# An attention kernel's opening reordered: identity products first, the sine's sign in ScalarE's copies, the second context's normalisation inside unit 0

**Trace summary.** One profiled execution on the slowest core, in us unless ns is written; L12 is line 12 of the kernel. 1 busy time (PEld: TensorE's weight loads), 2 busy tenths in 40 slices (PEclk: granted clock), 3 DMA queues, 4 the chain that ended last, 5 costly groups with the idle time before them and its releaser, 6 DMA issues.

```text
span 769.5 us, 11797 instructions; the slowest of 8 cores (766.8 to 769.5 us)
## 1 busy us (share of the span) xinstructions
PE 729.4 (95%) x4288; PEld 583.0 (76%) x4288; DVE 558.4 (73%) x1099; ACT 407.8 (53%) x715; POOL 227.9 (30%) x256
## 2 busy tenths in 40 slices
PE   2798999999999999999999999999999999999997
PEld 1466788888888888888888888888776366678844
DVE  4678899889969989986997997778466653335323
ACT  3456567775856776675677666575412414221331
POOL 2453244334324334332434433334600100001000
PEclk9998999999999999999999999999999999999999
DMA  8410010020020001002002000006099972899710
GB/s 238 154 56 0 1 56 8 2 62 8 1 62 1 8 8 56 8 8 56 8 0 63 6 3 8 1 9 168 7 284 281 311 217 66 266 280 308 242 56 4
DMA packets 56377, 65.10 MB, mean 85 GB/s; under 512 B 14760, under 2 KB 47992, under 8 KB 56320
## 3 DMA queue, kind: packets, MB, share of 16 engines
q1 hardware_dynamic: 56320, 64.36, 28.1%
HBM read 64.22 MB, written 0.10 MB: 84 GB/s over the span
## 4 chain that ended last, share of the span: by engine, by line
PE 73%; DVE 14%; issue 7%; DMA 2%; ACT 2%; POOL 1%; POOLq 0%; DVEq 0%; SPq 0%; ACTq 0%
PE ps L218 13%; PE ps L220 12%; PE ps L219 12%; PE ps L813 12%; PE ps L1699 3%; PE ps L1722 3%; DVE kcos L605 2%; DVE room L588 2%; PE ps L859 2%; PE ps L162 2%; PE ps L782 2%; PE ps L869 2%; DVE ksin L607 2%; DVE p_lo L624 2%; DVE clipped L616 1%
## 5 line engine op out<-in xcount | busy, mean ns | idle before, releaser
L448 POOL TENSOR_TENSOR keys<-kcos,ksin 128x512 f32<-128x512 f32 x128 | 164.2, 1283 | 306.0 <-DVE ksin L607 306.0
L517 ACT ACTIVATE p_hi<-clipped 128x512 fp32r<-128x512 f32 x128 | 81.3, 635 | 166.8 <-DVE clipped L616 166.8
L813 PEld LDWEIGHTS ps<-qblk,keys 128*128 128x128 f32 x1024 | 133.3, 192 | 14.3 <-POOL keys L448 2.7
L813 PE MATMUL ps<-qblk,keys 128*128 128x128 f32 x1024 | 136.7, 277 | 1.9 <-POOL keys L448 1.8
L616 DVE TENSOR_SCALAR clipped<-ps 128x512 f32<-128x512 f32 x128 | 87.6, 685 | 40.8 <-PE ps L813 40.1
L218 PE MATMUL ps<-zT_hi,wk_hi 128*128 128x512 f32 x256 | 112.7, 440 | 0.3 <-DVE kcos L605 0.2
L218 PE MATMUL ps<-p_hi,z_hi 128*128 128x512 f32 x256 | 102.2, 399 | 5.0 <-DVE p_lo L624 2.7
L605 DVE SCALAR_TENSOR_TENSOR kcos<-ps,kbias,cosT 128x512 f32<-128x512 f32 x128 | 94.9, 741 | 8.3 <-ACT ksin L509 8.0
L219 PE MATMUL ps<-zT_lo,wk_hi 128*128 128x512 f32 x256 | 100.5, 393 | 0.0
L220 PE MATMUL ps<-p_hi,z_lo 128*128 128x512 f32 x256 | 100.5, 392 | 0.0
L220 PE MATMUL ps<-zT_hi,wk_lo 128*128 128x512 f32 x256 | 100.4, 392 | 0.0
(11 more groups left out here) (334 smaller groups left out, 974.8 us busy)
## 6 DMA issues: line engine op xcount, KB each, us to landing
columns<-in_ctx_T SPq DMA_DIRECT2D x8, 1024.0 KB, 10.4
context<-in_ctx SPq DMA_DIRECT2D x8, 1024.0 KB, 13.8
e_up<-in_L_ffn_W SPq DMA_DIRECT2D x8, 1024.0 KB, 15.7
e_down<-in_L_ffn_W SPq DMA_DIRECT2D x8, 1024.0 KB, 15.2
room<-in_ctx SPq DMA_DIRECT2D x7, 1024.0 KB, 6.8
e_up<-in_L_ffn_w SPq DMA_DIRECT2D x8, 512.0 KB, 9.5
e_down<-in_L_ffn_w SPq DMA_DIRECT2D x8, 512.0 KB, 13.1
spiral_w<-in_L_attn_w SPq DMA_DIRECT2D x2, 1024.0 KB, 10.5
```

What stands on the lines that cost most here:

```text
L448: nc.gpsimd.tensor_tensor(out=keys[u % 2][:, t % HALF, (t // HALF) * HS:(t // HALF + 1) * HS], in0=kcos[t % 2][:], in1=ksin[t % 2][:], op= ...
L517: nc.scalar.activation(p_hi[n % NH][:], clipped[n % 2][:], ACT.Exp, scale=DH ** -0.5)
L813: last = nc.tensor.matmul(score_ps[t % 2][:, j * P:(j + 1) * P], keys[u % 2][:, j, t * P:(t + 1) * P], qblk[u % 2][:, j].rearrange("p a n ...
```

**Old kernel.**

| | us |
|---|---|
| time before, median of 3 runs (lowest to highest) | 771.59 (770.61 to 771.97) |
| profiled execution, its own time | 771.27 |
| span of its slowest core, 1 (all cores 766.8 to 769.5) | 769.5 |
| TensorE products busy | 729.4 (95%) |
| VectorE busy | 558.4 (73%) |
| ScalarE busy | 407.8 (53%) |
| GpSimd busy | 227.9 (30%) |
| TensorE's longest wait after its first product, 24.15 to 29.17, for VectorE's low part of a transposed block (line 640) | 4.9 |
| its next longest, 64.7 to 67.4, for the low part of the first probabilities (line 624) | 2.7 |

**Task.**

```
lat = layer_norm(latents, ln_lat_g, ln_lat_b)
ctx = layer_norm(context, ln_ctx_g, ln_ctx_b)
q = (lat @ Wq).reshape(b, n, HEADS, DHEAD).transpose(0, 2, 1, 3)
kv = ctx @ Wkv
k, v = jnp.split(kv, 2, axis=-1)
k = apply_rope(k, cos, sin)        # [x1*cos - x2*sin, x2*cos + x1*sin]
attn = clip(einsum('bhnd,bhsd->bhns', q, k) * DHEAD ** -0.5, -11, 11)
out = einsum('bhns,bhsd->bhnd', softmax(attn), v)
return out.reshape(b, n, INNER) @ Wo + bo
```

**Modification.** The prologue has a new START. VectorE normalises context 0 in two halves and splits the key weights in two parts at entries of the list, and no longer all at its head; ScalarE and GpSimd round and split context 0 at entries too. The key bias is copied by ScalarE, straight from PSUM and with the sign, and not by VectorE in three copies; the sign of the sine's first half goes into ScalarE's swap copy, and the product that negated sinT is gone. Context 1 is normalised in steps 0, 2 and 3 of unit 0. The rounding of a context moves from steps 1 and 3 of even units to 3 and 5. The first row of wv is scaled after the exponentials of step 1. TensorE makes 34 identity products ahead of its first transposes, and 20 and not 26 in the fifth layer.

```diff
--- before.py
+++ after.py
@@ -365,9 +365,11 @@
 
 
 
-    START = (("q", 0), ("q", 1), ("kbias", 0), ("turn", (0, 0)), ("q", 2), ("turn", (0, 1)), ("q", 3), ("key", 0), ("turn", (1, 0)), ("key", 1),
-             ("key", 2), ("q", 4), ("turn", (1, 1)), ("key", 3), ("kbias", 1), ("key", 4), ("q", 5), ("key", 5), ("stats", 0),
-             ("q", 6), ("key", 6), ("stats", 1), ("q", 7), ("key", 7), ("vbias", 0), ("key", 8), ("norm", 0), ("key", 9), ("norm", 1))
+    START = (("q", 0), ("q", 1), ("q", 2), ("znorm", 0), ("round", 0), ("wklo", 0), ("turn", (0, 0)), ("keepq", 0), ("kbias", 0), ("wklo", 1),
+             ("turn", (0, 1)), ("znorm", 1), ("q", 3), ("keep", 0), ("keepq", 1), ("key", 0), ("round", 1), ("turn", (1, 0)), ("key", 1), ("keepq", 2), ("key", 2), ("keepq", 3),
+             ("q", 4), ("keepq", 4), ("turn", (1, 1)), ("key", 3), ("kbias", 1), ("keep", 1), ("key", 4), ("q", 5), ("keepq", 5), ("key", 5), ("stats", 0),
+             ("q", 6), ("keepq", 6), ("key", 6), ("stats", 1), ("q", 7), ("keepq", 7), ("key", 7), ("vbias", 0), ("key", 8), ("key", 9))
+    FIRST_NORM_AT, ROUND_AT = {0: slice(0, 4), 2: slice(4, 6), 3: slice(6, 8)}, (3, 5)
 
     def sync(sp, load_next):
         sp.dma_start(c.cols[:], A["cols"]).then_inc(cols_loaded, 16)
@@ -449,11 +451,11 @@
                                     in0=kcos[t % 2][:], in1=ksin[t % 2][:], op=ALU.add).then_inc(key_ready, 1)
 
         context_root(0)
-        for hf in range(2):
-            pool.wait_ge(z_rounded, hf + 1)
-            nc.gpsimd.tensor_tensor(out=z_lo[0][:, halves(hf), 1:], in0=raw[:, halves(hf), 1:],
-                                    in1=z_hi[0][:, halves(hf), 1:].bitcast(F32), op=ALU.subtract).then_inc(z_split, 1)
         for part, i in START:
+            if part == "round":
+                pool.wait_ge(z_rounded, i + 1)
+                nc.gpsimd.tensor_tensor(out=z_lo[0][:, halves(i), 1:], in0=raw[:, halves(i), 1:],
+                                        in1=z_hi[0][:, halves(i), 1:].bitcast(F32), op=ALU.subtract).then_inc(z_split, 1)
             if part == "key":
                 add_key(i // ST, i % ST)
                 if i == HALF:
@@ -505,7 +507,7 @@
             act.wait_ge(key_mm, n + 1)
             if n >= 2:
                 act.wait_ge(key_ready, n - 1)
-            nc.scalar.copy(ksin[t % 2][0:64], keys_ps[t % 2][64:128])
+            nc.scalar.activation(ksin[t % 2][0:64], keys_ps[t % 2][64:128], ACT.Copy, scale=-1.0)
             nc.scalar.copy(ksin[t % 2][64:128], keys_ps[t % 2][0:64]).then_inc(key_swapped, 1)
 
         def exponentials(u, t):
@@ -529,25 +531,35 @@
                 nc.scalar.copy(mix[:, k, (u // 2) % 2, 8 * (u % 2):8 * (u % 2) + 8, :],
                                mix_ps[k].rearrange("p (h n) -> p h n", h=8)).then_inc(mix_copied, 1)
 
-        for hf in range(2):
-            round_context(0, hf)
+        def keep_key_bias(half):
+            at = slice(HALF * half, HALF * (half + 1))
+            act.wait_ge(kbias_mm, half + 1)
+            nc.scalar.copy(kbias[:, at], tail_ps[:, at])
+            nc.scalar.activation(kbias_swap[0:64, at], tail_ps[64:128, at], ACT.Copy, scale=-1.0)
+            nc.scalar.copy(kbias_swap[64:128, at], tail_ps[0:64, at]).then_inc(kbias_ready, 1)
+
         for part, i in START:
-            if part == "q":
+            if part == "round":
+                round_context(0, i)
+            if part == "keep":
+                keep_key_bias(i)
+            if part == "keepq":
                 act.wait_ge(q_mm, i + 1)
                 nc.scalar.copy(q[:, i].rearrange("p b n -> p (b n)"), q_ps[i % 4]).then_inc(q_act, 1)
             if part == "turn":
                 keep_turned(0, *i)
             if part == "key":
                 swap_key(i // ST, i % ST)
-        act.wait_ge(wvo_loaded, 32)
-        nc.scalar.activation(first_row, wv[0:1, 0, :], ACT.Copy, scale=c.col("L0_xattn_ln_ctx_g")[0:1]).then_inc(row_ready, 1)
         for u in range(UNITS):
             for t in range(ST):
                 if t == 1 and u > 0:
                     copy_mix(u - 1)
                 exponentials(u, t)
-                if u % 2 == 0 and t in (1, 3) and u // 2 + 1 < B:
-                    round_context(u // 2 + 1, t // 2)
+                if (u, t) == (0, 1):
+                    act.wait_ge(wvo_loaded, 32)
+                    nc.scalar.activation(first_row, wv[0:1, 0, :], ACT.Copy, scale=c.col("L0_xattn_ln_ctx_g")[0:1]).then_inc(row_ready, 1)
+                if u % 2 == 0 and t in ROUND_AT and u // 2 + 1 < B:
+                    round_context(u // 2 + 1, ROUND_AT.index(t))
                 group = turn_group(u, t)
                 if group and t < ST - 1:
                     keep_turned(*group)
@@ -673,15 +685,6 @@
             nc.vector.scalar_tensor_tensor(out=wk_lo[:, k, :], in0=wk[:, k, :], scalar=c.col("L0_xattn_ln_ctx_g", k),
                                            in1=wk_hi[:, k, :].bitcast(F32), op0=ALU.mult, op1=ALU.subtract).then_inc(wk_split, 1)
 
-        def keep_key_bias(half):
-            at = slice(HALF * half, HALF * (half + 1))
-            dve.wait_ge(kbias_mm, half + 1)
-            step.link(nc.vector.tensor_copy(kbias[:, at], tail_ps[:, at]))
-            nc.vector.tensor_copy(kbias_swap[0:64, at], kbias[64:128, at])
-            step.link(nc.vector.tensor_copy(kbias_swap[64:128, at], kbias[0:64, at]))
-            dve.sem_inc(kbias_ready, 1)
-
-
         for t in range(TT):
             last = nc.vector.bn_stats(lat_work.stats[:, t, :], x[:, t, :])
         step.link(last)
@@ -696,23 +699,21 @@
         last.then_inc(lat_ready, 1)
         for hf in range(2):
             context_stats(0, hf)
-        for hf in range(2):
-            context_norm(0, halves(hf))
-        for hf in range(2):
-            split_key_weights(hf)
-        dve.wait_ge(late_loaded, 48)
-        step.link(nc.vector.tensor_scalar(sinT[0:64], sinT[0:64], -1.0, None, ALU.mult))
         for part, i in START:
+            if part == "znorm":
+                context_norm(0, halves(i))
+            if part == "wklo":
+                split_key_weights(i)
             if part == "turn":
                 turned_rests(0, *i)
             if part == "key":
+                if i == 0:
+                    dve.wait_ge(late_loaded, 48)
+                if i % ST == 0:
+                    dve.wait_ge(kbias_ready, i // ST + 1)
                 key_products(i // ST, i % ST)
-            if part == "kbias":
-                keep_key_bias(i)
             if part == "stats":
                 context_stats(1, i)
-            if part == "norm":
-                context_norm(1, halves(i))
         dve.wait_ge(c.consts_loaded, 80)
         for u in range(UNITS):
             for t in range(ST):
@@ -725,8 +726,10 @@
                 if (u, t) == (0, 2):
                     dve.wait_ge(vbias_mm, 2)
                     nc.vector.tensor_copy(vbias[:], tail_ps[:, 0:NPAIR]).then_inc(vbias_ready, 1)
-                if u % 2 == 0 and t in (1, 3) and u // 2 + 1 < B:
-                    context_rests(u // 2 + 1, t // 2)
+                if u == 0 and t in FIRST_NORM_AT:
+                    context_norm(1, FIRST_NORM_AT[t])
+                if u % 2 == 0 and t in ROUND_AT and u // 2 + 1 < B:
+                    context_rests(u // 2 + 1, ROUND_AT.index(t))
                 if u % 2 == 1 and u // 2 + 2 < B:
                     if t in (2, 3):
                         context_stats(u // 2 + 2, t - 2)
@@ -765,6 +768,7 @@
                                                 start=k == 0, stop=k == KT - 1)
             return last
 
+        keep_clock(nc, tail_ps, ident, 34)
         pe.wait_ge(lat_ready, 1)
         for k in range(KT):
             for t in range(TT):
@@ -1861,7 +1865,7 @@
 
         keep_clock(nc, ps[:, 7, :], ident, 8)
         turn_h(0)
-        keep_clock(nc, ps[:, 7, :], ident, 26)
+        keep_clock(nc, ps[:, 7, :], ident, 20)
         pe.wait_ge(*gated_ready(1))
         for k in range(KT):
             last = nc.tensor.transpose(gated_ps[:, k * P:(k + 1) * P], gated[:, k].rearrange("p a r -> p (a r)"), ident[:])
```

**Estimate beforehand.** TensorE was taken to bound the kernel nearly everywhere (95% busy), so waits removed in the opening should arrive at the end. The terms summed 7.4 + 3.1 + 3.0 - 2.0 + 0.6 = 12.1, giving 759.5 us, between 756.0 and 764.0.

**Effect.** Run time went down by 1.2%.

| | before | after |
|---|---|---|
| time, median of 4 runs each (lowest to highest), us | 771.50 (770.61 to 771.97) | 761.96 (761.36 to 764.54) |
| ratio after to before, 95% interval | | 0.9884 (0.9859 to 0.9909) |
| profiled execution, its slowest core (1), span, us | 769.5 | 759.8 |
| median span of the cores, all executions, us | 768.2 (216 cores) | 758.55 (32 cores) |

The kernel became 9.5 us faster, and 9.65 by the last row. With the cores taken as independent its standard error is 0.1 to 0.4 us for every kernel.

What follows compares the result with a forecast made beforehand.

Steps and rivals of the forecast that it cites:

- The wait before the keys: In the opening, TensorE's 4.9 us standstill goes: first key product at about 24.6 for 32.6, 8.0 gained, 7.4 left after GpSimd's second split.
- The first weighing: Without context 1's normalisations ahead of the first clip, the first weighing starts at about 64.3 and not 67.43: 3.1 us gained.
- The clock behind it: Behind the 2.74 us wait before the first weighing, 3.0 of about 3.4 us lost to the lower clock come back.
- The charge for a fuller unit 0: Context 1's normalisations, about 2.5 us, move into unit 0, where VectorE's and TensorE's work are then even: 2.0 us charged.
- The 34 identity products: Ahead of the first transposes at 12.9, 3.9 us of idleness behind them should lose the clock they won: 0.
- The later rounding: Rounding of a context two steps later in even units: worth 0.
- the fifth layer: Product ready at 712.70, its transposes start at 713.51; six identity products less ahead of them give 0.6 us.
- The way to end slower: TensorE waits for VectorE in every even unit, half clock losing about 2 us in each of seven: about 773.5; slower 0.03.

**Why the prediction was right, and what it mis-sized.**

It forecast 759.5 us in a range of 756 to 764, from a sum of 12.1 us; 761.96 was measured, 9.5 us less than before.

**The main cause.** TensorE no longer waits 4.9 us before the keys. VectorE had stood behind GpSimd with two copies of four columns, 1.99 and 2.27 us long, and could not turn to the transposed block that TensorE needed. With nothing changed but these copies and the sine's sign put on ScalarE, the median core took 762.2 us against 768.2: 6.0 of the 9.65 us that the whole change brought by this measure. (The sign had cost VectorE a product of 0.68 us in the same place.) The copies ran in the kernel before as follows (timeline, core 1; under it GpSimd's two splits, 20.55 to 28.16, from the view of tile z_lo: shortest, median and longest in ns):

```profile
23.90 1.99 DVE L680 COPY kbias_swap<-kbias 64x4 f32<-64x4 f32 x1
...
44.56 1.27 DVE L680 COPY kbias_swap<-kbias 64x4 f32<-64x4 f32 x1
45.84 0.16 DVE L681 COPY kbias_swap<-kbias 64x4 f32<-64x4 f32 x1
```

```profile
L454 POOL TENSOR_TENSOR z_lo<-room,z_hi x2: 2328/3822/5316, 20.6 to 25.8; 128x1020 fp32r<-128x1020 f32 x2
```

A copy of this pair takes 0.16 us when GpSimd is idle, and 1.27 when an addition of 1.27 us runs there. The first dear copy ended at 23.90 + 1.99 = 25.89, GpSimd's first split at 20.55 + 5.32 = 25.87; the second at 25.91 + 2.27 = 28.18, GpSimd's second at 28.16. This agrees with the Trainium skill, SBUF — State Buffer, section "Who interferes with whom": a VectorE copy in a two-port mode and a GpSimd instruction exclude each other for a whole instruction, and whichever comes second waits. The cause is the meeting and not the copies: with them back on VectorE in the new order, where one split of 2.35 us ran there, the slowed copy took 0.63 us on a core where it met the split and 0.17 on one where it did not, and the kernel lost only 1.0 us (759.55 against 758.55, a difference of two standard errors).

**The wait before the keys, 7.4 us: right in kind, mis-sized.** The forecast of the first key was 24.6, and 25.1 was measured on the core it was read from, 7.5 us earlier than before. But 7.4 were to be left of it after the keys, and at the first scores 4.8 were on that core, 6.3 in the median. The term charged 0.6 for GpSimd's second split standing among the first keys. Two things were missing. The split held a product of VectorE for 2.31 us in place of 0.74, and through it the last transposed block: TensorE waited 1.17 + 0.33 us between the first and the fifth key. With the split two keys later the wait was 0.31, the first to the fifth key took 10.3 us and not 11.2 on five cores, and the kernel took 0.65 us less, which by itself is within noise. And behind the wait, and the narrow bias products ahead of it, two of eight cores ran at half clock, 1.65 us each; with five identity products in that place none of eight did in its profile. The kernel then took 0.85 us less in the median, of which 0.5 stood already ahead of that place, so its worth in the median stays open. Three other cores had lost clock just ahead of the first key, and took 11.5 to 12.1 us from the first to the fifth. For all its reordering, the changed kernel reaches the first scores at 52.6, and the kernel before with ScalarE's copies alone at 52.8.

**The first weighing, 3.1 us: right.** The forecast was that the first clip comes earlier without context 1's normalisation ahead of it. Between the first scores and the first weighing 8.9 us became 5.8, since the first clip stood behind no normalisation any more; with the normalisations put back TensorE waited 2.7 us there again.

**The clock behind it, 3.0 us: too large.** The forecast took back 3.0 of the time that half clock had cost behind that wait. It was read from the slowest core, which the clock had hit hardest: granted 0.86 of 56 to 80 us, which is 3.4 us, where the seven others had 0.93, 1.7 us.

**The charge for a fuller unit 0, 2.0 us: about right.** With the normalisations moved into unit 0, VectorE's folding of wv came late by 1.0 us for TensorE, and unit 1 lasted 30.3 us in place of 29.15, with a wait of 1.0 for a first copy of the mix that came late. Both waits are gone when the normalisations are put back. These two together are 2.15. With the normalisations back in the prologue the kernel took 2.45 us more, where 3.1 + 3.0 - 2.0 = 4.1 had been forecast; the excess of that forecast is about that of the clock.

**The 34 identity products, 0 us: too little.** They were said to leave 3.9 us of idleness before the first transposes at 12.9, and to lose by it what clock they won. That fits their price at full clock, about 0.2 us each (the 26 of the fifth layer, 5.97 us). But the first ones ran at about half that speed: of the 68 matmuls that the trace has for the 34 products, 20 fall between 2 and 6 us and 40 between 6 and 10. They lasted from 2.06 us up to the transposes at 11.83, with no idleness behind, and the transposes then took 1.10 us and not 1.94. Without them the first key started 1.5 us later in the median, and the kernel took 0.7 us more (759.25 against 758.55; standard error 0.4).

**The later rounding, 0, and the fifth layer, 0.6: right.** The way to end slower, a wait for VectorE and half clock in every even unit, did not come: the lead was 8.40 us at unit 2 and 8.34 at unit 15. With six identity products less ahead of them the transposes of the fifth layer followed their input 0.75 us sooner.

So the total fell 2.6 us short of the forecast by two terms that were too large, the wait before the keys and the clock. With each term as it measured in the median over the cores, the sum is 6.3 + 3.1 + 1.7 - 2.15 + 0.75 = 9.7, and 9.65 was measured.

**What to carry to other kernels.**

A tiny copy on VectorE from SBUF to SBUF lasted here until the GpSimd instruction beside it ended; look for short operations that end within a few hundredths of a microsecond of a long one of GpSimd, and put them on ScalarE, or where GpSimd is idle. One such wait has several cures that do not add up: moving the copies alone brought 6.0 of 9.65 us, and everything but that move brought 8.65. And a clock term is read from all the cores: the slowest may be the one that it hit twice as hard, and behind the same wait of a little over 1 us the clock fell on two cores and held on six.

**What the runs showed of the hardware.**

- The granted clock fell to half (1.2 GHz) on two of eight cores behind 1.1 us of one-column products and a wait of 1.17 us, after ten microseconds with only short waits, and on the other six, with waits of 1.17 to 1.19 us, it did not. With five identity products in that place (1.38 us in the timeline of core 1) it fell there on none of eight. On three of those six it had fallen just ahead of the first key instead (granted clock 0.73 from 24 to 28 us on one). In the kernel before, behind the same kind of products and a wait of 2.7 us ahead of the first weighing, it fell on all eight; in the changed kernel, behind them without a wait, on none.
- In the first stretch the profile's clock column does not show the half clock: it reads 1.00 from 12 to 20 us in the kernel without the first identity products, though its eight transposes took 1.94 us (1.10 with the identity products). There a product's own length is what to read. The Trainium skill, TensorE: Matmul & The Clock Gate, section "What's actually happening", has the engine cold by default at 1.2 GHz; the trace agrees, with 1.94 against 1.10.
- GpSimd's split of one context half took 2.34 us in the new order, where it had begun 1.05 us ahead of VectorE's split of the weights, and that one took 2.38 us for 1.28 alone. In the kernel before, where VectorE's two splits of the weights (2.47 us) and its product on sinT (0.68 us) ran meanwhile, GpSimd's first split took 5.32 us and its second 2.33. So the delay goes both ways.
